# A binarized convolution with group norm: x brought in a whole pair ahead of its statistics, and the work of each step in another order

### What does this kernel compute?

```python
def _gn(v, G=32, eps=1e-05):            # 32 groups of one channel each
    ...
    return ((g - m) / jnp.sqrt(s + eps)).reshape(v.shape)

def _L0_conv_ref(X, W, beta, v, bias, stride):
    ...
    B = jnp.sign(W[None] - mean + us[:, None, None, None, None] * std)
    Bf = B.reshape(M, -1).T
    wf = W.reshape(-1)
    alpha = jnp.linalg.solve(Bf.T @ Bf, Bf.T @ wf)
    W_eff = jnp.einsum('m,mhwio->hwio', alpha, B)
    sum_alpha = jnp.sum(alpha)
    ...
    for n in range(N):                  # N = 3
        An = jnp.sign(jnp.clip(X + v[n], 0.0, 1.0) - 0.5)
        out = out + beta[n] * (conv(An) + sum_alpha * bias[n])
    return out

x = x + _L0_conv_ref(_gn(x), L0_conv_W, L0_conv_beta, L0_conv_v, L0_conv_bias, 1)
```

### Which lines change?

x is transposed and copied five steps ahead in place of four, both halves in one step. The statistics of a pair, both halves and their spreading, are taken at the end of the step ahead of the one that uses them. The second addition of x moves into its own step, the root is waited for after the high sum, GpSimd's fills come ahead of its other setup, and 4 warm-up matmuls stand ahead of a set of transposes, in place of 10 behind them. `x_nat` and `x_ch` have one more tile each.

```diff
 LEAD = 4
-X_SLOTS, CH_SLOTS, S_SLOTS = 6, 3, 3
-WARM = 10
+IN_LEAD = 5
+X_SLOTS, CH_SLOTS, S_SLOTS = 7, 4, 3
+WARM = 4
...
 # GpSimd: fills of s_even's edges and of w_edge first
+            for b in range(S_SLOTS):
+                edge = s_even[b][:].rearrange("p s r h -> p (s r) h")
+                pool.memset(edge[:, :, 0], 0.0).then_inc(pads_ready, 1)
+                pool.memset(edge[:, :, HP - 1], 0.0).then_inc(pads_ready, 1)
+            pool.wait_ge(pads_ready, 2 * S_SLOTS)
+            pool.memset(w_edge[:], 0.0).then_inc(edge_zero, 1)
+            pool.wait_ge(edge_zero, 1)
             pool.wait_ge(w_loaded, 32)
             pool.tensor_copy(filt[0:96, :, 0, :, M_FIL], w_raw[0:96, :, 0, :]).then_inc(w_copied, 1)
             order_beta()
             split_ratios()
             pool.wait_ge(ratios_ready, 3)
-            for b in range(S_SLOTS):
-                edge = s_even[b][:].rearrange("p s r h -> p (s r) h")
-                pool.memset(edge[:, :, 0], 0.0).then_inc(pads_ready, 1)
-                pool.memset(edge[:, :, HP - 1], 0.0).then_inc(pads_ready, 1)
...
 # ScalarE
             def step(p):
-                if real(p + 3):
-                    copy_in(p + 3, 1)
                 if real(p + 2):
                     sign(p + 2, 2)
                 if real(p):
                     scale_out(p, 1)
                 if real(p + 2):
                     sign(p + 2, 0)
                 if real(p + 3):
                     take_root(p + 3)
-                if real(p + LEAD):
-                    copy_in(p + LEAD, 0)
+                if real(p + IN_LEAD):
+                    copy_in(p + IN_LEAD, 0)
+                    copy_in(p + IN_LEAD, 1)
                 if real(p + 3):
                     begin_signs(p + 3)
...
             take_root(0)
             copy_in(1, 0)
+            copy_in(1, 1)
             begin_signs(0)
+            copy_in(2, 0)
+            copy_in(2, 1)
...
 # VectorE
             def step(p):
-                q, r = p + 2, p + 3
-                if real(p - 1):
-                    add_x(p - 1, 1)
-                if real(r):
-                    lane_moments(r, 1)
-                    spread_lanes(r)
+                q, r, t = p + 2, p + 3, p + LEAD
                 if real(q):
                     weigh_high(q)
                     sum_half(q)
                 if real(p):
                     add_x(p, 0)
                 if real(r):
                     pair_moments(r)
-                    n = divide_variance(r, invert_root(r))
                 if real(q):
                     sum_high(q)
                 if real(r):
-                    make_thresholds(r, add_root(n))
+                    make_thresholds(r, add_root(divide_variance(r, invert_root(r))))
+                if real(p):
+                    add_x(p, 1)
                 if real(q):
                     sum_low(q)
                 if p == -2:
                     filter_parts()
-                if real(p + LEAD):
-                    lane_moments(p + LEAD, 0)
+                if real(t):
+                    lane_moments(t, 0)
+                    lane_moments(t, 1)
+                    spread_lanes(t)
...
             eliminate(0)
             eliminate(1)
             lane_moments(1, 0)
-            for m in range(2, M_FIL):
-                eliminate(m)
+            eliminate(2)
+            lane_moments(1, 1)
+            spread_lanes(1)
+            eliminate(3)
+            eliminate(4)
             substitute()
...
 # TensorE
                 if real(p):
                     convolve(p, 1)
                     bring_out(p, 0)
-                if real(p + LEAD):
-                    bring_in(p + LEAD, 0)
-                if real(p + 3) and p != -1:
-                    gather_lanes(p + 3)
                 if p == -1:
                     pe.wait_ge(hi_made, 1)
                     for _ in range(WARM):
                         nc.tensor.matmul(y_ps[:, 1, 0:128], ones[:], ones[:], start=True, stop=True)
+                if real(p + IN_LEAD):
+                    bring_in(p + IN_LEAD, 0)
+                if real(p + 3) and p != -1:
+                    gather_lanes(p + 3)
                 if real(p + 1):
                     convolve(p + 1, 0)
                 if p == -1:
                     gather_lanes(2)
                 if real(p):
                     bring_out(p, 1)
-                if real(p + LEAD):
-                    bring_in(p + LEAD, 1)
+                if real(p + IN_LEAD):
+                    bring_in(p + IN_LEAD, 1)
...
             bring_in(1, 1)
+            bring_in(2, 0)
+            bring_in(2, 1)
```

More of the change, by code:

```diff
@@ L311, in _ @@
             pool.wait_ge(w_signed, M_FIL)
-            pool.wait_ge(pads_ready, 2 * S_SLOTS)
             pool.memset(filt[0:C, :, 1, :, 0:M_FIL], 0.0).then_inc(corners_zero, 1)
@@ L315, in _ @@
             pool.wait_ge(corners_zero, 2)
-            pool.memset(w_edge[:], 0.0).then_inc(edge_zero, 1)
-            pool.wait_ge(edge_zero, 1)
             weigh_low(0)
@@ L667, in _ @@
             dve.wait_ge(pads_ready, 2 * S_SLOTS)
-            for p in range(-2, PAIRS + 1):
+            for p in range(-2, PAIRS):
                 step(p)
```

### Where does the old version spend its time?

One profiled execution on the slowest core, in us unless ns is written; L12 is line 12 of the kernel. 1 busy time (PEld: TensorE's weight loads), 2 busy tenths in 40 slices (PEclk: granted clock), 3 DMA queues, 4 the chain that ended last, 5 costly groups with the idle time before them and its releaser, 6 DMA issues.

```text
span 213.2 us, 4788 instructions
## 1 busy us (share of the span) xinstructions
PE 175.3 (82%) x1812; PEld 132.9 (62%) x1812; DVE 168.5 (79%) x422; ACT 139.9 (66%) x183; POOL 61.4 (29%) x76
## 2 busy tenths in 40 slices
PE   1675128969999999999999999999999998889771
PEld 0574018658777676767777676767676765657451
DVE  4369989478989898989898989888888989874141
ACT  2639157078787878787878787878787878673120
POOL 1279023313223323232323232323232323240000
PEclk9999999979999999999999999999999999999996
DMA  4899123032697978788798879879897455658524
GB/s 117 241 271 272 36 58 101 0 89 70 177 246 221 251 200 233 220 224 261 188 279 238 227 198 267 258 205 246 220 242 221 124 167 144 164 160 226 156 65 151
DMA packets 21030, 39.61 MB, mean 186 GB/s; under 512 B 9744, under 2 KB 9744, under 8 KB 21008
## 3 DMA queue, kind: packets, MB, share of 16 engines
q1 hardware_dynamic: 20272, 39.27, 66.7%
q10 hardware_dynamic: 736, 0.04, 0.2%
HBM read 13.15 MB, written 12.85 MB: 122 GB/s over the span
## 4 chain that ended last, share of the span: by engine, by line
DVE 46%; ACT 21%; issue 13%; PE 11%; DMA 5%; SPq 2%; DVEq 0%; ACTq 0%
DVE y_nat L546 9%; ACT signs L348 8%; DVE s_even L612 8%; DVE raw_stats L555 7%; ACT y_ch L361 6%; ACT x_ch L343 4%; PE conv_ps L722 4%; DVE neg_thr L591 4%; DVE hi_part L601 4%; DVE hi_part L599 4%; DMA x_nat<-in_x 3%; ACT root L353 2%; PE x_ps L684 2%; PE y_ps L757 2%; DVE lane_stats L562 2%
## 5 line engine op out<-in xcount | busy, mean ns | idle before, releaser
L722 PE MATMUL conv_ps<-s_even,w_mm 128*64 128x448 f16 (+1 forms) x576 | 104.7, 336 | 2.4 <-DMA s_odd<-s_even 2.4
L725 PE MATMUL conv_ps<-s_odd,w_mm 128*64 128x448 f16 (+2 forms) x576 | 104.6, 324 | 0.0
L348 ACT ACTIVATE signs<-x_ch,neg_thr 128x784 f16<-128x784 f32 x96 | 85.4, 941 | 20.5 <-DVE neg_thr L591 20.5
L722 PEld LDWEIGHTS conv_ps<-s_even,w_mm 128*64 128x64 f16 x576 | 61.3, 111 | 30.1 <-issue 4.3
L725 PEld LDWEIGHTS conv_ps<-s_odd,w_mm 128*64 128x64 f16 x576 | 61.4, 111 | 0.1
L546 DVE SCALAR_TENSOR_TENSOR y_nat<-y_ps,y_const,x_nat 112x1024 f32<-112x1024 f32 (+1 forms) x32 | 36.6, 1142 | 11.3 <-PE y_ps L742 11.3
L684 PE MATMUL x_ps<-ident,x_nat 112*128 112x112 f32 x224 | 32.1, 291 | 13.2 <-ACT x_ch L343 10.2
L555 DVE BATCH_NORM_STATS2 raw_stats<-x_ch 128x6 f32<-128x448 f32 (+1 forms) x64 | 33.0, 558 | 11.1 <-ACT x_ch L343 11.1
L303 POOL TENSOR_SCALAR lo_part<-signs,ratio_lo 128x1568 f16<-128x1568 f16 x16 | 25.6, 1599 | 56.1 <-ACT signs L348 55.9
L307 POOL TENSOR_SCALAR lo_part<-signs,ratio_lo 128x1568 f16<-128x1568 f16 x16 | 25.1, 1572 | 57.4 <-DVE half_hi L605 53.5
L742 PE MATMUL y_ps<-ident,y_ch 128*112 128x128 f32 x224 | 30.9, 278 | 8.5 <-DVE y_nat L546 7.5
(11 more groups left out here) (106 smaller groups left out, 100.6 us busy)
## 6 DMA issues: line engine op xcount, KB each, us to landing
x_nat<-in_x SPq DMA_DIRECT2D x16, 448.0 KB, 5.3
out<-y_nat SPq DMA_DIRECT2D x16, 448.0 KB, 3.7
s_odd<-s_even SPq DMA_DIRECT2D x32, 203.0 KB, 2.9
s_odd<-s_even SPq DMA_DIRECT2D x32, 188.5 KB, 3.0
x_nat<-in_x SPq DMA_DIRECT2D x16, 336.0 KB, 4.8
out<-y_nat SPq DMA_DIRECT2D x16, 322.0 KB, 2.6
s_odd<-s_even SPq DMA_DIRECT2D x32, 14.5 KB, 2.6
x_nat<-in_x SPq DMA_DIRECT2D x16, 14.0 KB, 5.4
```

Source lines behind the costliest of these rows:

```text
L348: act.activation(signs[q % 2][:, n, :, a, :], x_ch[q % CH_SLOTS][:, :, a, :], ACT.Sign, bias=neg_thr[q % 2][:, n, a:a + 1]).then_inc(signe ...
L722: last = nc.tensor.matmul(low[:, 0:n * ROWS], wt, s_even[b][:, part, r0:r0 + 2 * n, t:t + H], start=first, stop=end)
L725: last = nc.tensor.matmul(high[:, 0:m * ROWS], wt, s_odd[b][:, part, r0:r0 + 2 * m, t:t + H], start=first, stop=end and not at_edge)
```

### How fast was the old version?

| | us |
|---|---|
| time, median of 3 runs | 214.75 (213.79 to 215.58) |
| the profiled execution: time | 215.01 |
| the profiled execution: span of the trace | 213.2 |
| busy: TensorE (PE) / VectorE (DVE) / ScalarE (ACT) / GpSimd (POOL) | 175.3 / 168.5 / 139.9 / 61.4 |
| one step in the middle (two successive high sums on VectorE start at 75.61 and 86.25) | 10.65 |
| VectorE's waits from 60 to 195 us for the x copy / for the root | 5.5 in 11 / 4.3 in 12 |
| ScalarE's waits from 60 to 195 us for thresholds | 15.7 in 12 |

### What was expected?

The prediction took a new loop through TensorE's second x transposes, at 11.1 us a step, to bound the middle. 214.75 + 4.5 (steps) - 4.5 (start) - 0.3 (tail) gave about 214.5 us, range 209.5 to 218.5.

### Did it help?

New time over old: 0.970, so faster.

| | before | after |
|---|---|---|
| time, median of 4 runs each, us | 214.27 (213.06 to 215.58) | 208.23 (206.80 to 208.55) |
| ratio, 95% interval | | 0.970 (0.963 to 0.978) |
| the profiled execution: time, us | 215.01 | 208.55 |
| the profiled execution: span, us | 213.2 | 206.8 |

The kernel is 3.0% faster. The ratios of this document leave out executions that took over 1.5% longer than the fastest one of the same kernel.

The account below looks back on a forecast made before the run.

Parts of the forecast that it names:

- Another loop closes: Middle steps: TensorE's second x transposes, their copy, first sign, y copy and next first y transposes form a loop of 11.1 us.
- 10.85, and hand-overs of about 0.25 make it 11.1 us: Middle steps: the new loop's listed parts, from y transposes through convolution to y copy, plus hand-overs, give the step time.
- 0.45 us worse in 11 steps: Middle steps, pairs 0 to 10: each step takes 0.45 us longer than the 10.65 us before.
- +4.5 us: All steps together: net loss from 11 slower steps, after the twelfth gives 0.45 us back.
- The twelfth has no x left to bring in and gives 0.45 back: Twelfth step: with no x left to bring in, it gains 0.45 us.
- The start gains 4.5 us: Start: 2.6 us from six fewer warm-up matmuls, the rest from earlier x transposes and statistics filling gaps; 4.5 us together.
- VectorE's waits for the x copy and for the root go: Middle steps, VectorE: both waits vanish, so VectorE alone would need about 10.2 us a step.
- The way to 206 us: Middle steps: if the new loop has slack and VectorE sets the step, 11 steps fall by 0.4 us; no separate chance.

### Why was the prediction wrong?

**The main cause of the gain.** The statistics left the loop that set the step. Before, VectorE's statistics of a half waited 0.5 us in each step for its x copy, which stood on ScalarE behind the first signs and the y copy, and the next thresholds waited for the statistics: 10.64 us a step. Three waits of the kernel before from 60 to 195 us (engine, line, what it waited for; us in total, times, longest; PEld is TensorE's loading of weights), and VectorE's statistics in the changed kernel (timeline):

```profile
DVE raw_stats L555 <- ACT x_ch L343: 5.5, 11, 0.5
PE y_ps L742 <- DVE y_nat L546: 6.0, 11, 0.6
PEld x_ps L692 <- DVE spread_stats L565: 3.7, 12, 1.1
```

```profile
96.59 1.97 DVE L558 BATCH_NORM_STATS2 raw_stats<-x_ch 128x6 f32<-128x448 f32 x4
```

With x brought in a pair earlier the statistics wait for nothing. A step takes 10.34 us, and less where no x is left to bring in; together these are 4.6 of the 6.4 us between the two traces. The other two waits come back in the price of the new loop, below. It takes two parts of the change to get this: with the early x alone the kernel was 4.5% slower (steps of 10.33 and 13.6 us by turns), with the second addition of x moved alone it was unchanged (1.004, 10.64 us), and with these two and nothing else it took 0.981 of the time before (0.973 to 0.989), with the 10.34 us step of the whole change (0.970, 0.963 to 0.978).

**"Another loop closes": right.** The prediction said that TensorE's second x transposes, now followed by their copy, the first sign, the y copy and the next first y transposes, would form a new loop that sets the step. The trace of the changed kernel shows just this loop, without slack, and TensorE has 55% of the chain that ended last, after 11% before.

**"10.85, and hand-overs of about 0.25 make it 11.1 us": this is the step that failed.** The loop is 10.34 us long. From start to start its parts are: y copy to first y transposes 1.05, those to the convolution 1.94, the convolution 3.56, second y transposes 0.70, second x transposes to their copy 0.78, copy 0.63, signs 1.68; the sum is 10.34. The prediction had 1.24 (0.99 and the hand-overs) for the first, and then 2.20, 3.57, 0.81, 0.77, 0.72 and 1.79. Two mistakes make up the 0.76 us, and the second is the larger:

- Listed durations were taken where one instruction follows another on the same engine. On ScalarE the next instruction starts about 0.1 us before the end that is listed, and the timeline of the kernel before shows it: the 0.72 us x copy starts at 90.44 and its successor at 91.05, the 1.79 us signs start at 87.85 and the y copy at 89.55. Copy and signs were 0.20 us too long in sum.
- Waits of the kernel before, which the change takes away, were added up as if they were work: 0.56 us. The 2.20 us from the y transposes to the convolution held 0.25 us in which the gather waited for the statistics; 1.94 are left. The 0.81 us from the second y transposes to the x transposes held a gap of 0.15 us: by the program these transposes wait for the first half's x copy, which ended at 86.62, and their weights were loaded from 86.73. 0.70 are left. And from the y copy to the y transposes 1.05 us pass, not 1.24: only 0.05 us lie between the listed end of the one and the start of the other (87.89 to 87.94). The 0.29 us there in the kernel before (90.54 to 90.83) held a wait for the second addition of x, which the change moves ahead.

With the durations alone put right the sum would have been 10.9 us, still slower than the 10.64 before; it is the waits that turn the sign. "0.45 us worse in 11 steps" was 0.30 us better in ten of them and 0.12 worse in the first (10.74 against 10.62), and "+4.5 us" was -2.9 us up to the y copy of pair 11.

**"The twelfth has no x left to bring in and gives 0.45 back": right in kind, too small.** Where no x is left, the steps of pairs 12 and 13 took 9.70 and 9.93 us in place of 10.64 and 10.65: 1.7 us in all.

**"The start gains 4.5 us": 1.9 us.** The prediction took 2.6 of them from six warm-up matmuls fewer, and the rest from x transposes ahead of the warm-up that no longer wait. The first convolution did start 4.4 us earlier (34.29 in place of 38.66), but not for the fewer warm-up matmuls: with the early x, the moved addition and ten warm-up matmuls left in their old place it started at 34.33 all the same, since the x transposes ahead of the warm-up came at 29.50 in place of 32.65. At the first y copy 1.9 us are left:

- The filter is ready hardly sooner than in the kernel before (the part that the convolution needs first is begun at 34.05 there, 33.83 here). The extra pair's transposes and copies go ahead of the signs of pair 0, and VectorE waits 0.75 us for these signs. So VectorE, which makes the filter, is hardly sooner behind it either. What an earlier convolution could take away is the 2.67 us for which VectorE then waited in the kernel before, for the gather that stands behind the convolution; 0.17 are left of them, and the pair's statistics are summed 2.7 us earlier.
- The high sum that follows took 2.18 us in place of 0.98. It started while GpSimd weighed (39.95 to 41.52); in the kernel before it had begun at 43.72, when GpSimd was done (41.74). The 0.36 us wait for the root that is gone from VectorE's way makes up for a part of that.
- The granted TensorE clock fell to 0.50 from 35.4 to 38.6 us, after TensorE had waited 1.96 us for the filter. With ten warm-up matmuls in place of four it stayed at 1.00 from 35 to 40 us, and the first y copy came only 0.5 us sooner: VectorE was busy for 4.90 of these 5.00 us, and what followed waited for it.

Without the early x the other parts of the change brought the first y copy 3.7 us earlier, and the early x with the moved addition 3.1 us; the gains of the parts do not add up. These are single traces, and a part of the difference lies further ahead: eight x transposes at 12.4 us took 1.70 us in the changed kernel and 1.06 in that with the early x and the moved addition.

**"VectorE's waits for the x copy and for the root go": right, but only one of them counted.** In the kernel with the early x and the moved addition the 0.36 us root wait stays, and the step is 10.34 us. Where the root was waited for later and x came in as before, the step fell by 0.11 us: the high sum then met GpSimd's weighing and took 1.26 us in place of 0.98.

**The way to 206 us** was named, for a loop with slack and VectorE setting the step at about 10.2 us. The loop had no slack: it was merely short. With the second x copy put behind the y copy, which opens it, the step was 10.31 us, since a loop of that length through ScalarE's signs and VectorE's weighing lies beneath it. What the step would be with both loops open was not tried.

**What stays open.** Whether the rest of the new order (fills, warm-up, root) is worth anything on top of the early x and the moved addition: 0.970 and 0.981 have overlapping intervals, and the first y copy came at 45.13 us with the rest and at 43.90 without it.

### What carries over to other kernels?

Before a loop over several engines is priced, take its parts from start to start in the timeline, and ask of each gap in them whether the change takes it away. Here the price of the loop was 0.76 us too high: 0.20 of it were listed durations that overlap, and 0.56 were waits that the change removed, more than the whole effect of 0.30 us a step. When work is put ahead on an engine, look for what stood behind it in program order and holds a buffer that exists once: here an addition pushed back by 2 us of statistics cost 3.3 us in every other step, until it was moved too. And a change of order that does nothing by itself can be the condition for another; try the pair, not only each alone.

### What did the runs show of the hardware?

VectorE and GpSimd hold each other up over whole instructions. At the start of the changed kernel (timeline, VectorE, and then GpSimd):

```profile
26.71 0.97 DVE L615 TENSOR_TENSOR s_even<-half_hi,signs 128x1568 f16<-128x1568 f16 x1
27.59 0.16 DVE L580 RECIPROCAL inv_root<-root 128x2 f32<-128x2 f32 x1
27.86 1.26 DVE L585 SCALAR_TENSOR_TENSOR twice_dev<-moments,inv_root 128x2 f32<-128x2 f32 x1
29.16 0.16 DVE L589 TENSOR_TENSOR twice_dev<-twice_dev,root 128x2 f32<-128x2 f32 x1
...
26.77 2.35 POOL L311 TENSOR_SCALAR lo_part<-signs,ratio_lo 128x1568 f16<-128x1568 f16 x1 [5.19 <-ACT signs L349]
```

VectorE's sum starts first and keeps its usual 0.97 us; GpSimd's weighing, 1.57 us elsewhere, takes 2.35. Then VectorE's division, on two numbers a partition and 0.16 us elsewhere, takes 1.26 us and ends at 29.12, just where GpSimd's does (26.77 + 2.35). The reciprocal between them, with one tensor as its input, is not held. In the middle of the changed kernel the high sum takes 1.25 to 1.26 us in place of 0.98, and there too it starts while GpSimd weighs (one starts at 92.55, and GpSimd's weighing ends at 92.98). The Trainium skill's page "SBUF — State Buffer", section "SBUF: two separate sides", calls the pair of ports that VectorE and GpSimd share an exclusive lock: whoever starts first has it for the whole instruction. The trace agrees, with the two ends at 29.12 us.

A wait of TensorE can cost more than itself. In the kernel with the early x alone it had stood 2.45 us for the late addition; the granted clock in the stretch behind was 0.53, and eight transposes took 1.93 us in place of 1.08. It does not always: with the early x and the moved addition TensorE waited 2.13 us ahead of the x transposes at 40.43, and the granted clock from 41.5 to 45.2 us was 1.00.
